# Causal attention layers: where the score tasks and the value matmuls stand among the four tiles of a step

### Which function is being tuned?

```python
b, s, _ = x.shape                       # 2, 1024
q = _rope(heads(x @ wq)); k = _rope(heads(x @ wk)); v = heads(x @ wv)   # 16 heads of 8
scores = jnp.einsum('bhqd,bhkd->bhqk', q, k) * scale
scores = jnp.where(causal, scores, -jnp.inf)
attn = jax.nn.softmax(scores, axis=-1)
o = jnp.einsum('bhqk,bhkd->bhqd', attn, v)
return merge(o) @ wo
```

### What does the change do?

In the causal layers a step's instruction stream on TensorE is put in another order. Before: tiles 1 and 2, a score task, tiles 3 and 4, a score task, what is left of the step's tasks, then the values of the step before. After: tile 1, a score task, tile 2, a score task, tile 3, the values of the step before, tile 4, then what is left of the tasks (two in each of the first four steps, none in the others). The condition `i < 3` names three tiles, but `not (early_values and i == 2)` takes the third out. The layers with `full` keep their order: there `SIDES` is 2, so the old condition and the new one say the same. Waits, buffers, and the work of the other engines stay as they are.

```diff
+                        early_values = not full
                         for i, j in enumerate(st_order(u, at)):
                             item = ("st", u * 4 * NS + 4 * at + i)
                             ring_free(pe, item)
@@
                                 start=True, stop=True).then_inc(s.st, 1)
                             turn = ("turn", 2 * u + 1 + qc)
-                            if (SIDES == 2 or i % 2) and todo:
+                            if i < 3 and not full and todo and not (early_values and i == 2) or full and todo:
                                 run(todo.pop(0))
                             if (kb, i) == TURN_AT[qc] and turn in ring_at:
                                 ring_free(pe, turn)
                                 turn_max(turn[1], ring_bank(turn))
                             if full and i == 1:
                                 values_behind(0)
+                            if early_values and i == 2:
+                                values_behind(None)
                         while todo:
                             run(todo.pop(0))
-                        values_behind(1 if full else None)
+                        if not early_values:
+                            values_behind(1 if full else None)
```

### Where does the old version spend its time?

How to read it: one execution, slowest core, us unless ns; L and a number is a source line. 1 busy time by engine, 2 the same in 40 slices (tenths; PEclk the granted TensorE clock), 3 DMA queues, 4 the chain that set the end, 5 groups by cost and what they waited for, 6 DMA issues and landing times. The chain is left out here.

```text
span 2847.6 us, 50836 instructions
## 1 busy us (share of the span) xinstructions
PE 2601.4 (91%) x19260; PEld 981.4 (34%) x19308; DVE 2275.1 (80%) x3516; ACT 1872.0 (66%) x3741; POOL 524.2 (18%) x847
## 2 busy tenths in 40 slices
PE   6999799899999999889978999999998799978878
PEld 2437444222222223523322222222226323336346
DVE  5567545899999998688858999999994888765983
ACT  3213322599999998556655999999995666655303
POOL 0000001211111010122322110011102323222861
PEclk9999899799999999999986999999999899999989
DMA  4220131400000000311114000000000311010000
GB/s 134 81 63 2 49 90 54 142 22 21 22 22 20 19 18 26 92 64 45 41 33 145 22 22 19 17 20 21 22 27 15 106 44 49 33 31 31 0 0 17
DMA packets 71997, 120.82 MB, mean 42 GB/s; under 512 B 16905, under 2 KB 44041, under 8 KB 68586
## 3 DMA queue, kind: packets, MB, share of 16 engines
q1 hardware_dynamic: 71754, 117.57, 13.0%
HBM read 94.19 MB, written 23.33 MB: 41 GB/s over the span
## 5 line engine op out<-in xcount | busy, mean ns | idle before, releaser
L1353 ACT ACTIVATE arena<-ps 128x512 f32<-128x512 f32 (+3 forms) x2816 | 1424.3, 571 | 271.6 <-PE ps L1175 193.8
L1485 DVE TENSOR_REDUCE arena<-ps 128x1 f32<-128x1024 f32 x1024 | 1172.4, 1215 | 23.2 <-PE ps L1052 21.3
L1052 PE MATMUL ps<-arena 61*128 61x512 bf16 (+4 forms) x2816 | 853.0, 381 | 43.1 <-DVE arena L1485 20.0
L1175 PE MATMUL ps<-arena 64*128 64x512 bf16 (+4 forms) x2768 | 819.5, 371 | 47.7 <-ACT arena L1353 20.5
L1079 PE MATMUL ps<-arena 128*32 128x256 f32 (+2 forms) x9200 | 806.5, 422 | 1.1 <-POOL arena L1442 0.3
L1487 DVE CUSTOM_DVE_ANT_0 ps<-ps,arena 128x896 f32<-128x896 f32 (+7 forms) x512 | 376.1, 784 | 84.1 <-PE ps L1052 79.8
L1175 PEld LDWEIGHTS ps<-arena 64*128 64x128 bf16 (+1 forms) x2816 | 185.8, 95 | 705.7 <-ACT arena L1353 558.2
L1079 PEld LDWEIGHTS ps<-arena 128*32 128x32 f32 x9200 | 181.3, 108 | 415.3 <-ACT arena L1353 207.8
L1052 PEld LDWEIGHTS ps<-arena 61*128 61x128 bf16 (+1 forms) x2816 | 192.4, 96 | 167.0 <-DVE arena L1485 84.1
L356 PE MATMUL ps<-xnT,moe_up 128*128 128x512 f32 x448 | 218.7, 614 | 0.0
L1411 POOL TENSOR_TENSOR arena<-arena,ones 16x128 bf16<-16x128 f32 x96 | 43.0, 448 | 902.6 <-ACT arena L1338 847.4
(11 more groups left out here) (253 smaller groups left out, 2453.4 us busy)
## 6 DMA issues: line engine op xcount, KB each, us to landing
arena<-m_w SPq DMA_DIRECT2D x40, 256.0 KB, 3.2
arena<-f_q SPq DMA_DIRECT2D x60, 144.0 KB
arena<-f_k SPq DMA_DIRECT2D x180, 48.0 KB
arena<-in_w SPq DMA_DIRECT2D x4, 2048.0 KB, 9.9
arena<-a_q SPq DMA_DIRECT2D x14, 576.0 KB
arena<-a_k SPq DMA_DIRECT2D x42, 192.0 KB
a_q<-arena SPq DMA_DIRECT2D x44, 96.0 KB, 2.0
a_k<-arena SPq DMA_DIRECT2D x44, 96.0 KB, 2.0
```

The costliest lines, as they stand in the source:

```text
L1052: last = nc.tensor.matmul(at[:, k0 // CHUNK, 0:n], score_rows(Qop[par], j, slice(q0, q0 + P)), score_rows(Kop[par], j, slice(k0, k0 + n)), ...
L1175: nc.tensor.matmul(ps[:, ring_bank(item), off:CHUNK], shifted_rows(Kop[par], j, slice(kb * P, (kb + 1) * P)), shifted_rows(Qop[par], j, sl ...
L1353: nc.scalar.activation(pr[:, (at % 2) * 4 + j, off:CHUNK], ps[:, ring_bank(item), off:CHUNK], ACT.Exp).then_inc(s.ex, 1)
L1485: nc.vector.tensor_reduce(top, src, AXX, ALU.max).then_inc(s.sread, 1)
```

### How fast was the old version?

| what | value |
|---|---|
| median of three runs | 2862.12 us |
| the profiled execution | 2849.33 us |
| its span | 2847.6 us |
| PE busy, whole span | 2601.4 us (91%) |
| DVE, ACT, POOL busy, whole span | 2275.1, 1872.0, 524.2 us |
| a stretch in the first causal layer, 1352.60 to 1423.80 us: PE, DVE, ACT, POOL busy | 66.28, 57.80, 49.39, 22.63 us of 71.20 |
| a stretch in the second, 2349.30 to 2420.50 us: the same | 66.28, 57.17, 49.25, 21.62 us of 71.20 |
| granted clock in both stretches | 1.00 |

### Faster or slower?

Slower: a run takes 0.53% more time than it did.

The changed kernel takes 2874.06 us (median of 5 runs, 2870.80 to 2876.47). The kernel before, run on the same chip, takes 2859.55 us. The ratio is 1.0053, with a 95% interval of 1.0039 to 1.0067, so the change makes the kernel 0.5% slower, about 15 us.

What follows compares the result with a forecast made beforehand. TensorE was taken to bound the causal layers, with only its waits able to move. 32 us of added waits against 30 us removed gave +2 us, 2864 us, with a range of 2846 to 2884 us.

Steps and rivals of the forecast that it cites:

- TensorE bounds the causal layers and only its waits can move: Causal layers: TensorE is busy 66.28 of 71.20 us; the change removes no work, so only its waits can move.
- The chain from tile 4 to the values: Masked steps: exponential, GpSimd's mask and handing over let values start 1.8 us after tile 4; range 1.3 to 1.8 us.
- The added waits: Values behind masked steps: 0.2 to 0.7 us more in seven steps, about 2 us a unit, 32 us in all.
- The removed waits: Causal layers: tiles' waits for exponentials and about 1 us for VectorE mostly go, 15 us a layer, 30 us in all.
- the two sums nearly cancel: Whole kernel: 32 us added against 30 us removed gives +2 us, 2864 us.
- unmasked steps stay as they are: Unmasked steps of 2.72 us: 1.7 us of work lies between tile 4 and the values, so no change.
- the last unit suffers most: Last unit of a causal layer: with no tasks to fill in, it suffers most from the added waits; no size given.
- The way to the other side: Masked steps: mask arrives earlier, a unit loses only 1 us, 16 added against 30 removed, 2848 us; chance of faster 0.32.

### Why was the prediction right in direction and too small in size?

The kernel became 15 us slower, and 13.2 us of it lie in the two causal layers, where a unit with tasks takes 31.16 us instead of 30.22. The main cause, outright, is two waits of TensorE that come together. First, the value matmuls now stand ahead of a step's fourth score tile (tile 4), and behind masked steps they wait for the last exponential and GpSimd's mask: 14.8 us in the first causal layer, 0.2 us before. Second, the score tasks now stand right behind tiles 1 and 2, and in the fifth step of a unit both wait for VectorE, 0.82 us together. Neither move alone brings the loss. With only the values moved a unit took 30.47 us, 0.25 us more than before, and with only the tasks moved 29.95 us, 0.27 us less. It is the second move that costs, whichever of them comes second: the tasks cost 0.69 us a unit on top of the moved values, where the fifth step alone lost 0.79 us to its waits for VectorE, and the values cost 1.21 us on top of the moved tasks. Each cost was also taken away by itself, though the first of these two edits takes the fourth step's values from behind the waiting tasks as well. With the values put back to the end of the step behind masked steps only, a unit fell from 31.16 to 29.82 us. With the tasks spread again in the fifth step only, it fell to 30.10 us.

**That TensorE bounds the causal layers and only its waits can move** held. In one unit its idle time rose from 2.03 to 3.59 us at a granted clock of 1.00.

**The chain from tile 4 to the values, 1.8 us at full width and 1.3 us at least**, held: in the changed kernel's trace it is 1.82 us behind a 512-column tile (1360.64 to 1362.46), 1.72 us behind a 384-column one (1363.46 to 1365.18) and 1.39 us behind a 128-column one (1358.89 to 1360.28). The handing over was a little more than the estimated 0.1 us: 0.07 us from the exponential to the mask and 0.14 us from the mask to the values.

**The added waits, 2 us a unit and 32 us in all**, came out near in sum: the values wait 14.8 us in the first causal layer and 14.4 us in the second, 29.2 us in all, against 0.4 us before. The working had it less well. It counted seven steps at 0.2 to 0.7 us, which is 1.4 to 4.9 us, and 2 us lies near the low end; there are eight masked steps, and in a usual unit the values print 1.65 us of waits in five of them. That these waits hang on the mask is shown by masking one head of four: 0.97 us a unit less with the change, and 0.00 us in the kernel before.

**The removed waits, 30 us in all, are the step that failed.** The prediction took most of the tiles' waits for exponentials and about 1 us a layer of the waits for VectorE as gone, and foresaw no new wait for VectorE. In the trace the tiles' waits fell only from 9.4 to 6.3 us in the first layer and from 9.7 to 6.3 us in the second. Most of what stayed is one wait of 0.57 us a unit in the sixth step, behind ScalarE's copy of the finished sums, which the prediction named but did not price. The waits for VectorE did not fall but rose, from 2.4 to 5.8 us and from 2.6 to 5.6 us. Two tasks behind tiles 1 and 2 ask for PSUM room within one step's first half, before VectorE has read the fourth step's tasks (in the trace it is done at 1370.19 us, and the second task starts at 1370.24), and the values stand behind them. Taken together the printed waits for exponentials and for VectorE did not fall by some 10 us a layer, the printed part of the 15; they changed by +0.3 us in the first and by -0.4 us in the second. The forecast was 2 us more; about 15 us more were measured.

**That the two sums nearly cancel** was the forecast's weak place, and that its direction came out right is partly luck. It was the small difference of 32 and 30 us, two estimates of which one was off by far more than the 2 us between them.

**That unmasked steps stay as they are** missed a small gain. Where three steps in a row are unmasked, the distance went from 2.72 to 2.62 us in two of them and from 2.78 to 2.73 us in the third, 0.25 us a unit. This gain is had only once: from the fifth step's values to the eighth's it is 7.97 us with the tasks moved alone, 7.87 us with the values alone and 7.98 us with both, against 8.23 us before. That is one reason why the two moves don't add. Alone they brought -0.27 and +0.25 us a unit, together +0.94 us, 0.96 us more than their sum. That the gain comes only once accounts for 0.37 us of that. Another 0.21 us is the wait for VectorE in the fifth step: there the tasks' move costs 0.58 us by itself (2.85 after 2.27 us from the third step's values to the fourth's) and 0.79 us on top of the values' move. What makes the rest was not taken apart.

**That the last unit suffers most** held, for little. From the seventh unit's second copy of finished sums to the last copy of the layer it lost 1.48 us in the first and 1.10 us in the second causal layer, against 0.94 us in each other unit, 2.6 of 13.2 us in all. It waits longest for the mask (3.9 us for exponentials and masks between 1457 and 1492 us), but its one wait for a DMA shrank meanwhile from 8.6 to 6.8 us (both in the first layer).

**The way to the other side, a mask that comes earlier since ScalarE has caught up by tile 4**, did not come. ScalarE does catch up: ahead of tile 4's exponential at 1363.84 it sat idle for 0.44 us, and the mask starts 0.07 us after that exponential. But that was in the chain's 1.8 us already.

Not tried was a kernel free of both costs, with late values behind masked steps and spread tasks in the fifth step, so how far the new order could go is open. VectorE's lag in the fifth step is hardly a consequence of the mask: in the kernel with late values behind masked steps, where the values wait 0.2 us in the layer, the two tasks still wait 0.17 and 0.57 us there, against 0.19 and 0.63 us with the change. What such a wait costs depends on what stands around it. That kernel has 7.8 us of them in the layer and is still no slower than before.

### What carries over to other kernels?

When a consumer is moved ahead of the last producer of its step, count the work left between that producer's predecessor and the consumer, step by step and at the narrowest shapes: here the work left beside a chain of 1.4 to 1.8 us was 1.7 us at full width, but by estimate only 1.0 us at the narrowest, in steps that look alike in code. Two moves that both remove the same wait don't add their gains, but each brings its own cost, so test them apart before they go in together. And a wait that a trace shows goes only if what ends it comes earlier: list for each wait what will have changed for its releaser before it is booked as a gain.

### What did the runs show of the hardware?

Gaps of 0.1 us between matmuls of 512 columns weren't printed as idle, since the record of 0.38 us is longer than the 0.22 us between two starts; only the distance of starts (0.32 against 0.22 us) showed them. GpSimd's mask over four times as many columns took 0.64 us against 0.29 us. If the rest grows in proportion to the columns, an estimated 0.18 us of it does not depend on the size (0.293 us less a third of the difference of 0.344 us). From the last exponential's end to the mask's start it was 0.07 us, and from the mask's recorded end to the value matmuls 0.14 us.
